# Layer norms of a two-layer perceiver block: residual added in PSUM, rows centred in halves, reciprocal deviation applied downstream

**Profiler page.** How to read it: one execution, slowest core, us unless ns; L and a number is a source line. 1 busy time by engine, 2 the same in 40 slices (tenths; PEclk the granted TensorE clock), 3 DMA queues, 4 the chain that set the end, 5 groups by cost and what they waited for, 6 DMA issues and landing times.

```text
span 390.0 us, 5266 instructions
## 1 busy us (share of the span) xinstructions
PE 374.0 (96%) x2173; PEld 231.6 (59%) x2173; DVE 151.9 (39%) x324; ACT 85.4 (22%) x168; POOL 24.6 (6%) x46
## 2 busy tenths in 40 slices
PE   8879999999999999999999999999889999899997
PEld 6879677777795576665434344443265546564456
DVE  2074556676531245343222222222264244653221
ACT  1002334665330005002312212121102024110011
POOL 1060000000000100101000000000020100000210
PEclk9999999999999999999999999999999999999999
DMA  7999999500006000241999889899499600000000
GB/s 285 424 426 445 414 428 422 220 1 0 2 0 244 0 2 2 86 185 43 376 352 348 335 321 372 306 355 440 198 398 424 257 0 2 0 2 0 0 0 27
DMA packets 7654, 79.41 MB, mean 204 GB/s; under 512 B 976, under 2 KB 1744, under 8 KB 2640
## 3 DMA queue, kind: packets, MB, share of 16 engines
q1 hardware_dynamic: 7632, 79.09, 50.9%
HBM read 78.82 MB, written 0.26 MB: 203 GB/s over the span
## 4 chain that ended last, share of the span: by engine, by line
PE 83%; DVE 8%; DMA 5%; SPq 1%; POOL 1%; issue 1%; ACT 0%; POOLq 0%; DVEq 0%
PE ps L1292 10%; PE ps L1420 9%; PE ps L1037 7%; PE ps L1060 7%; DMA ra<-in_wq 5%; PE ps L1319 4%; PE ps L1317 4%; PE ps L1364 4%; PE ps L1128 4%; PE ps L1049 3%; PE ps L1324 3%; PE ps L1279 3%; PE ps L1252 3%; PE ps L1235 2%; PE ps L1173 2%; PE ps L987 2%
## 5 line engine op out<-in xcount | busy, mean ns | idle before, releaser
L1292 PE MATMUL ps<-rd,ra 128*64 128x384 f32 x224 | 39.2, 492 | 0.0
L954 PE MATMUL ps<-ones 128*128 128x256 bf16 x301 | 38.2, 279 | 1.0 <-POOL ones L371 1.0
L954 PEld LDWEIGHTS ps<-ones 128*128 128x128 bf16 x301 | 29.6, 100 | 8.1 <-issue 3.2
L1060 PEld LDWEIGHTS ps<-rd,ra 128*128 128x128 f32 x256 | 29.9, 192 | 4.4 <-issue 4.1
L1060 PE MATMUL ps<-rd,ra 128*128 128x128 f32 x256 | 31.3, 275 | 0.0
L1037 PE MATMUL ps<-rd 128*128 128x512 f32 x64 | 30.2, 594 | 0.0
L1292 PEld LDWEIGHTS ps<-rd,ra 128*64 128x64 f32 x224 | 14.8, 136 | 25.6 <-issue 25.6
L1420 PE MATMUL ps<-rd,xnT 128*128 128x512 f32 x64 | 28.0, 594 | 0.0
L438 ACT ACTIVATE ra<-ps,sv 128x1024 f32<-128x1024 f32 x16 | 17.8, 1115 | 35.9 <-DVE sv L659 35.9
L828 DVE COPY xnT<-ps 128x512 f32<-128x512 f32 x14 | 9.7, 692 | 38.8 <-PE ps L1319 38.8
L659 DVE TENSOR_REDUCE sv<-ps 128x1 f32<-128x1024 f32 x16 | 19.6, 1223 | 10.7 <-PE ps L1037 10.7
(11 more groups left out here) (232 smaller groups left out, 488.5 us busy)
## 6 DMA issues: line engine op xcount, KB each, us to landing
rd<-in_ring SPq DMA_DIRECT2D x16, 2304.0 KB, 9.1
rd<-in_f1gu SPq DMA_DIRECT2D x8, 1024.0 KB, 13.2
rb<-in_wb SPq DMA_DIRECT2D x1, 5120.0 KB, 34.3
ra<-in_e SPq DMA_DIRECT2D x2, 2560.0 KB, 14.7
rb<-in_b SPq DMA_DIRECT2D x1, 5120.0 KB, 20.4
ra<-in_wr SPq DMA_DIRECT2D x4, 1152.0 KB, 18.0
ra<-in_wq SPq DMA_DIRECT2D x4, 1024.0 KB, 15.8
ra<-in_f1s SPq DMA_DIRECT2D x1, 2048.0 KB, 25.8
```

The lines of the kernel that those rows point to most:

```text
L954: pe.matmul(ps[:, bank, 0:256], idle[:, 0:P], idle, start=True, stop=True)
L1060: ins = pe.matmul(ps[:, 6, 0:P], probT_x[u % 2][:, j, :], kvr[:, u % 2, j, :], start=(j == 0), stop=(j == J - 1))
L1292: ins = pe.matmul(ps[CAP * e:CAP * e + CAP, 2 + p % 2, 0:2 * I0].rearrange("p (g n) -> p g n", g=2), moe_xq[q % 2][:, c, CAP * e4:CAP * e4 ...
```

**Old kernel.**

| | us |
|---|---|
| profiled execution | 391.82 |
| its span | 390.0 |
| TensorE busy | 374.0 (96%) |
| VectorE busy | 151.9 (39%) |
| ScalarE busy | 85.4 (22%) |
| GpSimd busy | 24.6 (6%) |
| dummy products (L954), 301 of them | 38.2 |

**Modification.**

- **Residual.** In blocks 1 to 4 the product that ends the block starts from the identity times `x` (`residual`), so the bank holds the new residual stream; VectorE's add is gone there. ScalarE copies the bank to `x` later (`xT_copy_and_residual`) and raises `res_done`. Block 0 keeps its add, and so does the output.
- **Centring.** `centre(i)` takes statistics from the bank (from `x` at norm 1) and writes `xn = x - mean` in two halves of 256 columns without waiting for GpSimd. TensorE transposes the first half into bank 5 and the second into bank 6; ScalarE copies the first to `xnT`, VectorE the second. The next block's products start on chunks 0 and 1 and wait for the second copy at chunk 2.
- **Deviation.** `rstd`, half of it and its square come from GpSimd and are multiplied in later: into the exponentials' and tanh's scale, the rotations, the gates, the coefficients; `xn` itself is scaled on VectorE only for the experts' gather. In block 1 keys and values are computed token by column, scaled in ScalarE's copy, and the keys are then transposed on TensorE.
- **Dummies.** `LN_WARM` is 12 (18 at norm 1, none at norm 3), three behind the transposes; six in each attention give way to the identity product, and 54 in the retention become 46.
- **Order.** Products that overwrite the bank of the residual wait for `res_done`; keys and values of block 3 no longer do; GpSimd clears the value tiles behind `rstd_of`.

The diff, cut to its core:

```diff
+                if i:
+                    pool.wait_ge(rstd_ready, 2 * i)
+                    pool.tensor_scalar(half_rstd, rstd, 0.5, None, ALU.mult)
+                    pool.tensor_tensor(rstd2, rstd, rstd, ALU.mult).then_inc(rstd_ready, 1)
...
+            def xT_copy_and_residual(i):
+                act.wait_ge(xT_ps, 2 * i)
+                act.activation(xnT[:, 0:2, :].rearrange("p c t -> p (c t)"), ps[:, 5, 0:256], ACT.Copy).then_inc(xTa_ready, 1)
+                if i > 1:
+                    act.wait_ge(xn_ready, 2 * i + 1)
+                    act.activation(x[:, :], ps[:, ln_bank[i], :], ACT.Copy).then_inc(res_done, 1)
...
-                dve.wait_ge(rstd_ready, i + 1)
-                dve.tensor_scalar(xn[:, :], x[:, :], mv[:, 0:1], rstd, ALU.subtract, ALU.mult).then_inc(xn_ready, 1)
+            def centre(i):
+                src = x[:, :] if i == 1 else ps[:, ln_bank[i], :]
+                link(dve.bn_stats(stats, src))
+                dve.bn_aggr(mv, stats).then_inc(var_ready, 1)
+                dve.wait_ge(var_ready, i + 1)
+                for half in range(2):
+                    cols = slice(256 * half, 256 * half + 256)
+                    dve.tensor_scalar(xn[:, cols], src[:, cols], mv[:, 0:1], None, ALU.subtract).then_inc(xn_ready, 1)
+                dve.wait_ge(xT_ps, 2 * i + 1)
+                dve.tensor_copy(xnT[:, 2:4, :].rearrange("p c t -> p (c t)"), ps[:, 6, 0:256]).then_inc(xT_ready, 1)
...
-                        act.activation(p, p, ACT.Exp, scale=sc_qk if a == 0 else att_hd[a] ** -0.5).then_inc(aexp[a], 1)
+                        act.activation(p, p, ACT.Exp, scale=exp_scale).then_inc(aexp[a], 1)
...
+                    dve.tensor_scalar(oT, ps[:, 1, :], sc_vo, None, ALU.mult).then_inc(aoT_sb[a], 1)
...
-                add_residual(ps[:, 2, :], sc_vo if a == 0 else None)
...
+            dve.tensor_scalar(xn[:, :], xn[:, :], rstd, None, ALU.mult)
             place(0, 4)
...
+            link(dve.tensor_scalar(coef[:, 0:2 * DENSE], coef[:, 0:2 * DENSE], rstd, rstd, ALU.mult, ALU.mult))
...
-            link(dve.scalar_tensor_tensor(ret_aw, ret_ag, 0.5, gnwb[:, 0, :], ALU.mult, ALU.mult))
+            link(dve.scalar_tensor_tensor(ret_aw, ret_ag, half_rstd, gnwb[:, 0, :], ALU.mult, ALU.mult))
...
+                warm = 3 if ln_bank[i] != 3 else 0
+                if i != 3:
+                    keep_clock(LN_WARM + (6 if i == 1 else 0), warm)
+                for half in range(2):
+                    pe.wait_ge(xn_ready, 2 * i + half)
+                    for c in (2 * half, 2 * half + 1):
+                        ins = pe.transpose(ps[:, 5 + half, c % 2 * P:(c % 2 + 1) * P], src[:, c, :], ident)
+                    ins.then_inc(xT_ps, 1)
+                keep_clock(3, warm)
+                pe.wait_ge(xTa_ready, i)
+
+            def residual(bank, i, first):
+                pe.wait_ge(res_done, i)
+                pe.matmul(ps[:, bank, :], ident, x[:, :], start=first, stop=False)
...
+                    if a == 0 and g == 1:
+                        pe.wait_ge(aq_sb[0], 1)
+                        pe.transpose(ps[:, 1, 256:384], att_kv[:, 0:P], ident).then_inc(akv_ps[0], 1)
...
-                keep_clock(6, 3)
+                residual(2, ln, True)
                 pe.wait_ge(aoT_sb[a], 1)
                 for c in range(C):
-                    ins = pe.matmul(ps[:, 2, :], att_oT[a][:, c, :], e_wo[:, c, :], start=(c == 0), stop=(c == C - 1))
+                    ins = pe.matmul(ps[:, 2, :], att_oT[a][:, c, :], e_wo[:, c, :], start=False, stop=(c == C - 1))
...
+            pe.wait_ge(res_done, 2)
             gate_up(0, 0)
...
+            residual(7, 2, False)
             give_back(PAIRS - 1, True).then_inc(moe_done, 1)
...
-            keep_clock(54, 2)
+            residual(1, 4, True)
+            keep_clock(46, 2)
```

More of the change, by code:

```diff
@@ L35 @@
 EPS = 1e-5
-LN_WARM = 26
+LN_WARM = 12
 PAIR_GU = 2 * C * I0
@@ L472, in _ @@
             latT_copy(2)
+            def xT_copy_and_residual(i):
[4 more added lines that the diff above has]
+                    act.activation(x[:, :], ps[:, ln_bank[i], :], ACT.Copy).then_inc(res_done, 1)
             def attention(a):
                 n = att_banks[a]
+                xT_copy_and_residual(1 if a == 0 else 3)
+                if a == 0:
+                    act.wait_ge(akv_ps[0], 1)
+                    act.wait_ge(rstd_ready, 2)
+                    act.activation(att_kv, ps[:, 1, 0:256], ACT.Copy, scale=rstd).then_inc(aq_sb[0], 1)
                 for half in range(2):
@@ L705, in _ @@
             dve.wait_ge(o_ps, 1)
-            add_residual(ps[:, 4, :])
+            dve.tensor_tensor(x[:, :], ps[:, 4, :], x[:, :], ALU.add).then_inc(res_done, 1)
+            dve.wait_ge(res_done, 1)
             def attention(a):
@@ L956, in x_transposes @@
             def x_transposes(i):
[L957 to L959 removed]
                 src = xn[:, :].rearrange("p (c q) -> p c q", c=C)
[L961 to L964 removed]
+                if i == 0:
+                    pe.wait_ge(xn_ready, 1)
+                    for c in range(C):
+                        ins = pe.transpose(ps[:, 7, c * P:(c + 1) * P], src[:, c, :], ident)
+                    ins.then_inc(xT_ps, 1)
+                    keep_clock(16)
+                    return
+                warm = 3 if ln_bank[i] != 3 else 0
[5 more added lines that the diff above has]
+                        ins = pe.transpose(ps[:, 5 + half, c % 2 * P:(c % 2 + 1) * P], src[:, c, :], ident)
+                    ins.then_inc(xT_ps, 1)
+                keep_clock(3, warm)
[3 more added lines that the diff above has]
+                pe.matmul(ps[:, bank, :], ident, x[:, :], start=first, stop=False)
             def qrk_products(g):
@@ L1147, in keys_values @@
                     if a == 0:
-                        for c in range(C):
-                            ins = pe.matmul(ps[:, 1, 0:P], e_wk0[:, c, :], xnT[:, c, :], start=(c == 0), stop=(c == C - 1))
-                        ins.then_inc(akv_ps[a], 1)
-                        for c in range(C):
-                            ins = pe.matmul(ps[:, 2, 0:P], xnT[:, c, :], e_wv0[:, c, :], start=(c == 0), stop=(c == C - 1))
-                        ins.then_inc(akv_ps[a], 1)
+                        for k, w in enumerate((e_wk0, e_wv0)):
+                            for c in range(C):
+                                if k == 0 and c == 2:
+                                    pe.wait_ge(xT_ready, 2)
+                                ins = pe.matmul(ps[:, 1, k * P:(k + 1) * P], xnT[:, c, :], w[:, c, :],
+                                                start=(c == 0), stop=(c == C - 1))
+                        ins.then_inc(akv_ps[0], 1)
                     else:
-                        pe.wait_ge(res_done, 3)
                         for c in range(4):
@@ L1187, in attention @@
                         chunks = [i] if a == 0 else [2 * i, 2 * i + 1]
-                        pe.wait_ge(aq_sb[a], chunks[-1] // 2 + 1)
+                        pe.wait_ge(aq_sb[a], chunks[-1] // 2 + (2 if a == 0 else 1))
                         pe.wait_ge(ak_sb[a], 1)
```

153 lines of the change are left out of this document (88 added, 65 removed).

**Forecast.** TensorE's work and its waits, with five serial norm gaps of some 23.7 us, were taken to bound the kernel. Gains of 10.55 less costs of 0.51 gave 10.0 off 391.88: 381.8 us, range 379.9 to 385.2.

**After the run.** Faster: a run takes 2.7% less time than it did.

The changed kernel takes 382.12 us (median of 379.82 to 382.83) where the kernel before, on the same chip, takes 392.06 (391.7 to 393.56): ratio 0.9731, 95% interval 0.9695 to 0.9767, or 9.1 to 12.0 us. The forecast was 381.8. The profiled execution took 381.55, its span is 379.8 (before: 391.82 and 390.0), mean granted clock 1.0. Their start moves too, with the landing of those weights, between 23.66 (e5) and 26.62 us (e8). Both stand ahead of all five norms; effects under 3 us are therefore read from the traces and not from totals.

The account below looks back on a forecast made before the run.

Parts of the forecast that it names:

- Norm gaps: From a block's last product to the next block's first: 4.71 to 4.78 us shrink to 2.5, at norm 1 to 3.05.
- the transpose of the keys: Added on TensorE in the first attention, behind norm 1: costs 0.13 us, bounds 0 and 0.5.
- the SBUF rate: Were centring as fast as from SBUF, first halves come some 0.1 us earlier at four norms; gains about 10.9.
- Statistics from PSUM: VectorE's norm statistics read from PSUM at norms 2 to 5: bounded by 0.69 and 0.75 us, taken as 0.69.
- Half a row from PSUM: VectorE's centring of 256 columns at norms 2 to 5: between 0.35 and 0.48 us, taken as 0.48.
- What releases the next product: Behind the norm, the dummies' end at 2.5 us starts the next product; ScalarE's copy is seen earlier, at 2.37.
- Second half: Chunk 2 of the next product finds VectorE's copy ready with 0.15 us margin; rival: it waits at four norms, 383.4, chance 0.10.
- Costs elsewhere: Losses outside the norms, at identity products, experts' entry, exponential and retention gates: 0.51 us in all.
- The experts' stall: At the experts' entry, added scaling and a coefficient step delay VectorE: 0.2 us, bounds 0 and 0.5.
- The identity products: Replacing VectorE's residual add at norms 2 to 5, mostly beside other work: 0.05 us in all, bounds 0 and 0.4.
- Transfers: Rival: weight transfers pace the experts, so 1.6 + 2.26 us won ahead of them is lost: 385.7, chance 0.06.
- Clock: Rival: fewer dummies let TensorE's clock fall from 2.4 to 1.2 GHz behind norms: near 400 us, chance 0.03.

Follow-up runs that it names:

- e5: The kernel before with only the new dummy counts (12 ahead, 18 at norm 1, none at norm 3; 3 behind): 394.67 us, ratio 1.0061.
- e8: The changed kernel without the three dummies behind the transposes, and with xn scaled before VectorE's wait for the positions: 382.78 us, ratio 0.972.
- e2: The changed kernel with VectorE adding the residual again at norms 2 to 5, without identity product or ScalarE's copy of x: 385.86 us, ratio 0.9818.
- e6: The changed kernel without any dummies at norms 1 to 5, the other dummies kept: 388.11 us (381.41 to 390.0), too spread for a ratio.
- e7: The changed kernel without dummies at the norms, in the attentions and in the retention; those at the start stay: 388.63 us, ratio 0.989.
- e10: As e9, and VectorE also centres the row in one operation and copies all four transposed chunks in one: 396.33 us, ratio 1.0133.
- e1: The changed kernel, but VectorE centres only once GpSimd's reciprocal deviation is there: 387.43 us, ratio 0.9863.
- e3: The changed kernel, but the first transposes also wait for the second half of the centred rows: 384.26 us, ratio 0.9808.
- e9: The changed kernel with the changes of e1, e2 and e3 together: 392.07 us, ratio 1.0008.
- e11: e9 with 26 dummies ahead of the transposes again at norms 1, 2, 4 and 5: 391.3 us, ratio 0.9955.
- e4: The changed kernel with the old dummy counts, 26 ahead at norms 1, 2, 4 and 5 and 5 behind: 386.24 us, ratio 0.9866.
- e12: e10 with 26 dummies ahead of the transposes again at norms 1, 2, 4 and 5: 394.37 us, ratio 1.0033.

**Why the prediction was right.**

**Norm gaps.** Predicted starts 3.05 at norm 1 and 2.5 at the others; the timelines have 3.01, 2.52, 2.52, 2.50, 2.52. The predicted gain of 10.55 has the 0.13 for the transpose of the keys taken off, which stands behind the boundary, in attention 1; without it 10.68 were predicted, and 10.66 measured by starts, 10.99 by boundaries. The difference of 0.33, 0.07 to 0.09 at each of norms 2 to 5, is a term that the sum did not have: the router's product took 1.08 before, with its first weight load behind an idle engine, and 0.99 now, with that load 0.09 ahead under the dummies. So 10.99 is not the SBUF rate for which the prediction had about 10.9.

**Statistics from PSUM**, taken at 0.69: 0.70. **Half a row from PSUM**, taken at 0.48 between 0.35 and 0.48: 0.48, and the two 0.88 together. **ScalarE's copy** 0.38 as taken.

**What releases the next product.** The prediction let the dummies' end (2.5) decide, with ScalarE's copy seen at 2.37. The copy ended at 2.38, and the first weight load follows at 2.43. Without the dummies the first matmul starts 0.09 earlier, but the product ends no sooner (e8): the copy decides. The number was right and its reason was not; that the two stood about 0.1 apart was luck.

**Second half.** Predicted margin 0.15, measured none: the eight weight loads of L1312 take 0.97, so they stand 0.11 apart and the fifth is at 162.55 + 0.44 = 162.99, just when VectorE's copy (ends 162.94) can be seen (0.05 later). The time of the copy was right (2.87 for 2.89). The product's need was put too late by 0.17, as its weights are loaded ahead of it. The rival was worth nothing; a product that started earlier would meet it, which no run tried.

**Costs elsewhere.** Predicted 0.51, and 0.64 with the keys' transpose; measured 0.52 in the two attentions, the experts and the retention (0.15 + 0.16 + 0.10 + 0.11). In attention 1 these are the transpose (0.11 in the chain) and the scale of the values (L799, 0.75 for 0.69); in attention 2, which the prediction calls attention 1 as the code counts from 0, the exponential's 0.09 (722 ns for 630); in the retention the two gates (L911, L912, 0.75 for 0.69 each). The experts' stall was 0.16 to 0.19 for 0.2 (the scaling took 0.49, not 0.55); the weight load of their first transposes waited 0.57, above the 0.1 to 0.5 foreseen, but TensorE's own last product (L1319) runs beside that wait until 174.26. The identity products, taken at 0.05, cost nothing (e2). One thing the prediction missed: ScalarE's table load, which stood in idle time behind the retention's square root before, now follows the copy of x at norm 5. In the timeline of ScalarE:

```profile
335.33 0.59 ACT L488 ACTIVATE x<-ps 128x512 f32<-128x512 f32 x1
335.94 1.28 ACT L595 ACT_TABLE_LOAD   x1
337.23 0.46 ACT L595 ACTIVATE ra<-ps,sv 128x128 f32<-128x128 f32 x1
```

VectorE's operand of that exponential (L946) is ready at 337.17, so at most 0.06 is late.

**The total.** Forecast 10.0 off the kernel before, 10.2 off the span: 0.33 more at the boundaries and 0.12 less cost, against 0.21 more in block 0. That the median (382.12) came within 0.3 of the 381.8 is partly luck, as the four executions spread over 3.0 us, two at clock 1.0 and two at 0.995 and 0.996.

**Rivals.** Transfers: the experts' stage kept its length, so the 4.1 us won ahead of it stayed won. Clock: it did not decide here, but its mechanism is real, as e5, e6, e7 and e10 all lose the clock behind norms. The row that the prediction had for it, a slowest dummy of 421 ns, says nothing of the norms: in both kernels these dummies stand in the first 5 us of the execution. What the prediction did not see is that twelve dummies held the clock beside the short staircase and not beside a long one. With twelve, below a clock of 0.995 were none of the nine runs of the changed kernel and e8, none of four in e1, one of four in e2 and in e3 each, four of ten in e9, six of ten in e5, and all four in e10; with 26, none of ten in e11, but one of four in e4 and five of ten in e12, so 26 are no surety either. **Left open:** of the gain, 8.65 + 2.37 is assigned by experiment, but the second step changes centring and copy together, and how it divides between them was not tried. Why the clock falls in some executions of a kernel and not in others is open as well.

**What to carry to other kernels.**

At a serial hand-off, price the steps one by one and move off the path whatever only scales the result: here the reciprocal deviation, at 4.9 us for five norms, was worth more than the add (2.35) and the split (1.8). When a stretch that is filled with dummy work gets shorter, cut the filler with it, or the filler becomes the path (4.1 us); but filler cut without shortening the stretch cost clock here (ratio 1.0061). Judge such a change from one fixed event to the end of the first real work behind it, because starts move against dummies and weight loads (e3: 1.06 by starts in the chain, 1.81 by ends).

**What the runs showed of the hardware.**

- The clock's fall is a matter of executions, not only of kernels: with no dummies at the norms one run held 1.0 and took 381.41, two others had 0.978 and 389.8 and 390.0. One profile would have supported either story.
- A pointer scalar has a price on both engines: 0.06 on VectorE (0.69 to 0.75 at 512 columns), 0.09 on ScalarE (630 to 722 ns).
- GpSimd's one-column step L383 took 0.38 at norm 1, where VectorE centred from SBUF beside it (timeline of the changed kernel below), and 0.22 at norms 2 to 5, where it centred from PSUM. The runs tie it to VectorE's centring from SBUF: with that beside it at all five norms (e2) the step took 0.30 to 0.38 at all five, and with VectorE waiting instead (e1, e9) 0.22 at all five, norm 1 included.

```profile
135.12 0.62 DVE L624 TENSOR_SCALAR xn<-x,sv 128x256 f32<-128x256 f32 x2
135.17 0.38 POOL L383 TENSOR_SCALAR sv<-sv 128x1 f32<-128x1 f32 x1 [105.88 <-DVE sv L620]
```

- ScalarE's table load took 1.28, and the activation behind it started at once (337.23). The Trainium skill's "ScalarE: Activation LUTs", section "What ACT_TABLE_LOAD costs", gives the same 1283 ns, and a drain of about 1.38 us beside it. No such drain is seen here, where the engine had finished its copy 0.02 before the load and began the next activation 0.01 behind it.
